# Earlier rounding of x for two chunks, later weight differences, in a linear-attention and ternary feed-forward kernel

**Profiler page.** One profiled execution on the slowest core, in us unless ns is written; L12 is line 12 of the kernel. 1 busy time (PEld: TensorE's weight loads), 2 busy tenths in 40 slices (PEclk: granted clock), 3 DMA queues, 4 the chain that ended last, 5 costly groups with the idle time before them and its releaser, 6 DMA issues.

```text
span 1946.1 us, 40448 instructions; the slowest of 8 cores (1927.9 to 1946.1 us)
## 1 busy us (share of the span) xinstructions
PE 1874.4 (96%) x14882; PEld 1025.9 (53%) x14882; DVE 1211.4 (62%) x1838; ACT 945.4 (49%) x1261; POOL 378.3 (19%) x476
## 2 busy tenths in 40 slices
PE   5899998999999889999999999999999999999997
PEld 5576776767776534444444444444444444444443
DVE  0465756878887768965655655656556556556553
ACT  1566676677777533343443444435334434444340
POOL 2011111332221174211110211211111112112110
PEclk9899999999999889999999999999999999999999
DMA  9989998688776533346366365364562652644636
GB/s 147 257 246 290 251 282 246 203 245 259 230 214 185 173 103 78 82 135 152 95 166 134 84 161 133 107 162 111 139 152 91 170 132 86 162 123 116 152 79 191
DMA packets 246145, 317.38 MB, mean 163 GB/s; under 512 B 176960, under 2 KB 185280, under 8 KB 241856
## 3 DMA queue, kind: packets, MB, share of 16 engines
q1 hardware_dynamic: 210720, 192.62, 37.9%
q0 software_dynamic: 34944, 121.65, 23.8%
q10 hardware_dynamic: 288, 0.52, 0.1%
HBM read 251.82 MB, written 37.75 MB: 149 GB/s over the span
## 4 chain that ended last, share of the span: by engine, by line
PE 91%; DMA 4%; DVE 2%; issue 2%; ACT 0%; SPq 0%; POOL 0%; DVEq 0%; POOLq 0%; ACTq 0%
PE pb L857 25%; PE pb L949 16%; PE pb L673 11%; PE pS L857 8%; PE pb L686 5%; PE pb L787 5%; PE pb L797 3%; PE pD L949 3%; PE pS L949 3%; PE pD L857 2%; DMA wk_sb<-wk 2%; PE pb L720 2%; PE pb L916 1%; PE pb L763 1%; DMA s1x<-s_hbm 1%
## 5 line engine op out<-in xcount | busy, mean ns | idle before, releaser
L949 PE MATMUL pb<-ring,hqT 128*128 128x512 fp8e4 x1408 | 391.0, 379 | 0.0
L609 POOL TENSOR_TENSOR ht<-ht,hq 128x512 f32<-128x512 f32 x112 | 141.7, 1265 | 476.9 <-ACT hq L1515 476.9
L857 PE MATMUL pb<-wgs,xA 128*128 128x512 fp8e4 x896 | 230.0, 379 | 0.0
L949 PEld LDWEIGHTS pb<-ring,hqT 128*128 128x128 f16 x1408 | 137.7, 98 | 166.9 <-issue 3.1
L1536 ACT ACTIVATE ht<-ht,cons,qm 128x1024 f32<-128x1024 f32 x128 | 148.5, 1230 | 97.1 <-DVE qm L1228 90.6
L1173 DVE TENSOR_TENSOR ht<-pb,ht 128x512 f32<-128x512 f32 x128 | 88.3, 691 | 141.7 <-ACT ht L1496 98.1
L857 PE MATMUL pb<-wus,xS 128*128 128x512 fp8e4 x672 | 172.5, 379 | 0.0
L1496 ACT ACTIVATE ht<-pb,cons,xsc 128x512 f32<-128x512 f32 x128 | 99.4, 777 | 140.1 <-PE pb L857 103.2
L1236 DVE TENSOR_SCALAR hq<-ht 128x1024 f16<-128x1024 f32 x128 | 87.6, 696 | 121.1 <-DMA hqT<-hq 90.3
L1208 DVE TENSOR_REDUCE amp<-ht 128x1 f32<-128x1024 f32 x128 | 154.9, 1210 | 2.1 <-issue 0.2
L673 PE MATMUL pb<-xTb,wq_sb 128*128 128x128 bf16 x2048 | 125.6, 225 | 20.5 <-DMA wq_sb<-wq 18.6
(11 more groups left out here) (183 smaller groups left out, 3133.2 us busy)
## 6 DMA issues: line engine op xcount, KB each, us to landing
ring<-w_hbm SPq DMA_DIRECT2D x124, 512.0 KB, 4.8
x_c<-x SPq DMA_DIRECT2D x32, 512.0 KB, 8.0
s_hbm<-x_c SPq DMA_DIRECT2D x32, 512.0 KB, 6.6
s1x<-s_hbm SPq DMA_DIRECT2D x32, 512.0 KB, 3.9
r2t<-s_hbm SPq DMA_DIRECT2D x32, 512.0 KB, 5.1
y<-r2t SPq DMA_DIRECT2D x30, 512.0 KB, 2.7
wgs<-wg POOLq DMA_DIRECT2D x12, 1024.0 KB, 20.0
p0in<-wu POOLq DMA_DIRECT2D x24, 512.0 KB, 6.5
```

The costliest lines, as they stand in the source:

```text
L609: eng.tensor_tensor(hsl, hsl, gsc[p % 2], ALU.mult).then_inc(p_m1, 1)
L857: mm = eng.matmul(bank[:], xo[:, x0 + ic * 128:x0 + (ic + 1) * 128], wsb[:, w0 + ic * step:w0 + ic * step + 512], start=first and ic == 0, ...
L949: mm = eng.matmul(bk[r][:], hqT[k][:, kt * 128:(kt + 1) * 128], ring[l % 4][:, wo_:wo_ + 512], start=(kt == 0), stop=(kt == 31))
```

**Starting point.**

| what | value |
|---|---|
| median of 3 runs | 1948.65 us (1945.7 to 1949.04) |
| profiled execution, its own time | 1947.69 us |
| its span on the slowest core (the 8 cores: 1927.9 to 1946.1) | 1946.1 us |
| TensorE busy | 1874.4 us (96%) |
| VectorE busy | 1211.4 us (62%) |
| ScalarE busy | 945.4 us (49%) |
| GpSimd busy | 378.3 us (19%) |
| TensorE busy in 630 to 660, 660 to 690, 690 to 720 us | 23.82, 26.57, 22.98 us of 30 |
| granted clock in these three | 0.91, 0.81, 0.99 |
| POOL busy in 690 to 720 us | 29.19 us of 30 |

**Task.**

```python
# x: (8, 4096, 1024) float32, 16 heads of 64
def _hla(x, W_q, W_k, W_v, W_o):               # second-order linear attention, causal
    def step(carry, qkv):
        S_K, C_QV, G = carry
        k_C = jnp.einsum('bhk,bhkv->bhv', k_t, C_QV)
        G = G + k_t[..., :, None] * k_C[..., None, :]
        S_K = S_K + k_t[..., :, None] * k_t[..., None, :]
        C_QV = C_QV + q_t[..., :, None] * v_t[..., None, :]
        o_t = jnp.einsum('bhk,bhkv->bhv', q_t, jnp.einsum('bhkj,bhjv->bhkv', S_K, C_QV) - G)
    ...
    return out @ W_o

def _weight_quant(w):                          # ternary: -1, 0 or 1 times one scale
    scale = 1.0 / jnp.clip(jnp.mean(jnp.abs(w)), 1e-05)
    return jnp.clip(jnp.round(w * scale), -1.0, 1.0) / scale

def _act_quant(x):                             # 8 bits, one scale for each row
    scale = 127.0 / jnp.clip(jnp.max(jnp.abs(x), axis=-1, keepdims=True), 1e-05)
    return jnp.clip(jnp.round(x * scale), -128.0, 127.0) / scale

def _bitlinear(x, w):
    return jnp.einsum('bsi,oi->bso', _act_quant(x), _weight_quant(w))

x = _layernorm(x + _hla(x, ...))
gate, up = _silu(_bitlinear(x, w_gate)), _bitlinear(x, w_up)     # 1024 -> 4096
x = _layernorm(x + _bitlinear(gate * up, w_down))                # 4096 -> 1024
```

**Change tried.**

- The ternary units are spread over steps 14 to 31 instead of 14 to 30 (18 steps instead of 17). VectorE's last four are placed one by one in step 31, between the residual, the statistics and the products of chunk 0 (`last_units`).
- Units from 72 on use a longer list of input buffers (`P0_LATE`); three more lie in `wq_sb`, and are loaded once all Q products are done.
- x of chunks 0 and 1 is loaded, scaled, rounded and transposed in steps 16 to 22, in memory of its own (`s1_in`, `xq_at`, and `xA`, which no longer lies over attention tiles). That of chunk 2 is loaded from step 30 on, and rounded ahead of chunk 1's second product.
- GpSimd makes all of T3 after the attention is done (before: eleven of sixteen in step 31). VectorE makes T2 two products later, and twelve of T1 instead of eight after the second pair of chunks. The third pair waits for T1, T2 and T4 by quarters.
- In the DMA queue chunk 0's first hidden transposes, load 3 and the transpose of chunk 2 stand ahead of the first pieces of the down weights.

```diff
-    lo, hi = (min(max(k - 14, 0), 17) * 96 // 17 for k in (i, i + 1))
+    lo, hi = (min(max(k - 14, 0), 18) * 96 // 18 for k in (i, i + 1))
+P0_LATE = (0, 1, 2, 3, 4, 5, 0, 1, 2, 3, 4, 5, 0, 1, 8, 9, 10, 2, 3, 0, 1, 8, 9, 10)
...
+        xA = [E(nc.sbuf_tensor(f"xA{i}", [128, D], F16)) for i in range(2)]
...
+        p0ins += [wq_sb.ap().bitcast(F32)[:, k * D:(k + 1) * D] for k in (1, 2, 3)]
+        s1_in = [wus.ap().bitcast(F32)[:, 4096:5120]] * 2 + [s1x[:]] * (NC - 2)
+        xq_at = ([wus.ap().bitcast(F16)[:, o:o + D] for o in (10240, 11264)]
+                 + [xq[c % 2][:] for c in range(2, NC)])
...
-                if i == NC - 3:                       # sync
-                    e.wait_ge(t_Q, 2 * NC)
-                    load(0)
...
-                if i == NC - 3:
+                if i == 16:
+                    load(0)
+                if i == 19:
                     x_T(0)
+                    load(1)
+                if i == 22:
+                    x_T(1)
                 if i == NC - 2:
-                    load(1)
+                    load(2)
...
-            x_T(1)
             attention_done(e)
+            for j in range(4):
+                h_T(0, 0, j)
+            load(3)
+            x_T(2)
             for l in range(4):
                 ring_load(l)
             for k in range(2):
                 r2_load(0, k)
-            load(2)
-            for j in range(4):
-                h_T(0, 0, j)
-            load(3)
-            x_T(2)
             load(4)
...
-                if i == NC - 1:                       # gpsimd
-                    ...
-                    for t in range(5):
-                        make_T3(t)
                 if i >= 1:
                     rsqrt(i - 1)
                 pump(i)
-                if i == NC - 1:
-                    for t in range(5, 11):
-                        make_T3(t)
-
-            for t in range(11, 16):
+            attention_done(e)
+            for t in range(16):
                 make_T3(t)
...
             def p5(n, p):                             # tensor
+                if n == NPL:
+                    e.wait_ge(v_T1, 4 * (p // 2) + 4)
...
-                if n == NPL:
-                    e.wait_ge(v_T1, 16)
-                    e.wait_ge(p_T4, 16)
...
-                if i == NC - 3:                       # vector
-                    e.wait_ge(t_K, 2 * NC)
-                    x_scales(0)
+                if i == NC - 1:
+                    last_units(0, 1)
+                    residual1(i)
+                    stats1(i)
+                    last_units(1, 2)
+                    mul0(0, 4)
+                    normalise1(i)
+                    last_units(2, 3)
+                    mul0(0, 5)
+                    last_units(3, 4)
+                    break
                 if i == NC - 2:
                     mul0(0, 0)
-                    mul0(0, 1)
-                    h_max(0, 0, 0)
                 pump(i)
+                if i == NC - 2:
+                    h_max(0, 0, 0)
+                if i in (17, 20):
+                    x_scales(i // 20)
+                if i in (18, 21):
+                    x_round(i // 21)
...
             h_max(0, 0, 1)
-            x_scales(1)
-            mul0(0, 4)
-            residual1(NC - 1)
-            stats1(NC - 1)
-            mul0(0, 5)
-            normalise1(NC - 1)
-            h_max(0, 0, 2)
-            x_round(1)
             mul0(0, 6)
+            h_max(0, 0, 2)
+            x_scales(2)
             mul0(0, 7)
...
                 if p == 0:
                     h_round(0, 0, 2)
                     h_round(0, 0, 3)
-                if p in (1, 5):
-                    x_scales(2 + p // 4)
-                if p in (3, 7):
-                    x_round(2 + p // 4)
-                make_T2(p)
+                    x_round(2)
+                if p == 3:
+                    x_scales(3)
+                if p == 5:
+                    x_round(3)
+                if p >= 2:
+                    make_T2(p - 2)
...
-                    for t in range(8, 16):
+                    for t in range(4, 16):
                         make_T1(t)
```

More of the change, by code:

```diff
@@ L171, in build_program @@
         d_x, d_s1 = sems("d_x", 3), sems("d_s1", 3)
-        d_p0, d_w8 = sems("d_p0_", 2 * NP0), sems("d_w8_", 8)
+        d_p0, d_w8 = sems("d_p0_", 2 * NP0 + 3), sems("d_w8_", 8)
         d_ps = sems("d_ps", NPS)
@@ L240, in build_program @@
         p0lo = E1(nc.sbuf_tensor("p0lo", [128, D], BF16))
-        p0acc = E1(nc.sbuf_tensor("p0acc", [128, 48], F32))
         p0sum = E1(nc.sbuf_tensor("p0sum", [128, 3], F32))
@@ L267, in build_program @@
         xq = [E2(nc.sbuf_tensor(f"xq{i}", [C, D], F16)) for i in range(2)]
[L268 to L271, removed]
+        hq = [E2(nc.sbuf_tensor(f"hq{i}", [C, 1024], F16)) for i in range(4)]
         ht = [E2(nc.sbuf_tensor("ht0", [C, INNER], F32))]
@@ L278, in build_program @@
         wT4 = E2(nc.sbuf_tensor("wT4", [128, 16 * D], FP8))
-        hq = [E2(nc.sbuf_tensor(f"hq{i}", [C, 1024], F16)) for i in range(4)]
+        xS1 = E2(nc.sbuf_tensor("xS1", [128, 512], F16))
+        xS2 = E2(nc.sbuf_tensor("xS2", [128, 512], F16))
+        xS4 = E2(nc.sbuf_tensor("xS4", [128, 512], F16))
         hqT = [E2(nc.sbuf_tensor(f"hqT{i}", [128, INNER], F16)) for i in range(2)]
@@ L302, in build_program @@
                    for t in (wgs, wus) for k in range(4)][:NPS]
+        p0acc = xA[1].ap().bitcast(F32)[:, 0:48]
         p0ins = [t[:] for t in p0in] + [t.ap().bitcast(F32)[:, o:o + D] for t in (wus, wgs)
                                         for o in (6144, 7168)]
+        p0ins += [wq_sb.ap().bitcast(F32)[:, k * D:(k + 1) * D] for k in (1, 2, 3)]
         p0w8 = [wgs[:, 16384 + b * D:16384 + (b + 1) * D] for b in range(8)]
+        s1_in = [wus.ap().bitcast(F32)[:, 4096:5120]] * 2 + [s1x[:]] * (NC - 2)
+        xq_at = ([wus.ap().bitcast(F16)[:, o:o + D] for o in (10240, 11264)]
+                 + [xq[c % 2][:] for c in range(2, NC)])
         NSQ = sum(on_act(u) for u in range(96))
@@ L317, in p0_buf @@
         def p0_buf(u):
-            return u % (2 * NP0) if u < 72 else u % NP0
+            return u % (2 * NP0) if u < 72 else P0_LATE[u - 72]
         def p0_uses(u):
@@ L341, in w8_room @@
             if u >= 64:
+                e.wait_ge(d_xop[0], 16)
+                e.wait_ge(d_xop[1], 16)
                 for m in range(32):
@@ L345, in w8_room @@
                 for m in (69, 70, 71):
+                    e.wait_ge(*unit_done(m))
+            if u >= 88:
+                for m in (81, 82, 83):
                     e.wait_ge(*unit_done(m))
@@ L393, in load @@
                 e.wait_ge(d_s1[c % 3], 16 * (c // 3 + 1))
-                eng.dma_start(out=s1x[:], in_=s1_hbm[c * C:(c + 1) * C, :]
+                if c >= 2:
+                    e.wait_ge(t_Q, 2 * NC)
+                eng.dma_start(out=s1_in[c], in_=s1_hbm[c * C:(c + 1) * C, :]
                               ).then_inc(d_s1l, 16)
@@ L405, in x_T @@
                 eng.dma_start(out=xA[k].ap().rearrange("p (b t) -> p b t", b=8),
-                              in_=xq[k][:], transpose=True).then_inc(d_xop[k], 16)
+                              in_=xq_at[c], transpose=True).then_inc(d_xop[k], 16)
             def ring_load(l):
@@ L537, in unit_load @@
                     e.wait_ge(*sum_done(45))
+                if p0_buf(u) > 7:
+                    e.wait_ge(t_Q, 2 * NC)
                 wi, b, ss = unit_of(u)
@@ L543, in unit_out @@
             def unit_out(u):
+                if u >= 32 and not p0_next(u):
+                    return
                 e.wait_ge(*unit_done(u))
@@ L557, in pump @@
                     for u in range(2 * NP0):
+                        unit_load(u)
+                if i == NC - 3:
+                    for u in (86, 87, 88):
                         unit_load(u)
@@ L620, in gpsimd @@
                         sum_load(k)
-                if i == NC - 1:
-                    e.wait_ge(t_V, 2 * NC)
-                    e.wait_ge(t_K, 2 * NC)
-                    for u in (93, 94, 95):
-                        e.wait_ge(*unit_done(u))
-                    for t in range(5):
-                        make_T3(t)
                 if i >= 1:
@@ L888, in p6 @@
                 e.wait_ge(s_b, 8 * (n - NPL) + p + 1)
+                if n == NPL:
+                    e.wait_ge(v_T2, 4 * (p // 2) + 4)
                 product(SETS[(p + n) % 2]["b"], xS2, 0, wT2, at_T(p), 1024, t_p6, False)
@@ L896, in p4 @@
                 e.wait_ge(v_d, 8 * (n - NPL) + p + 1)
+                if n == NPL:
+                    e.wait_ge(p_T4, 4 * (p // 2) + 4)
                 product(SETS[(p + n) % 2]["b"], xA[1], 512, wT4, at_T(p), 1024, t_g1, False)
@@ L1065, in pump, with last_units @@
                 for u in quants_at(i):
+                    if i == NC - 2 and u == quants_at(i)[2]:
+                        mul0(0, 1)
                     if not on_act(u):
                         unit_q(u)
```

(56 more changed lines are left out.)

**Effect.** Change in run time: -0.55%.

| what | before | after |
|---|---|---|
| ratio of the times | 1 | 0.9945 (95% interval 0.9928 to 0.9961) |
| profiled execution, its own time | 1947.69 us | 1939.52 us |
| its span on the slowest core | 1946.1 us | 1938.0 us |
| VectorE busy | 1211.4 us | 1218.0 us |
| GpSimd busy | 378.3 us | 385.0 us |

The ratio times the median of before, 1948.65 us, is 1937.9 us: 10.7 us faster, with an interval of 7.6 to 14.0 us. (Three of the changed kernel's executions and one of the kernel before, in which one die was granted a lower clock, are left out of it; the changed kernel's others took 1933.34 to 1939.52 us.)

The account below looks back on a forecast made before the run. TensorE's path was taken to set the end, with some 26 us to be had in waits and lower clock. A gain of 19.5 less about 3 gave 16.5 us saved: 1932 us, range 1923 to 1943 us.

Parts of the forecast that it names:

- The waits and the lower clock that go away, 16 us, and 3 to 4 us more in VectorE's lighter queue, 19.5 in all: On TensorE's path between about 636 and 760 us: early x removes waits and lower clock, 19.5 us gained before give-back.
- 4.4, 5.9 less 1, most of 5.7, and 5 us: Parts of the 16 us: TensorE's waits of 4.4, 5.9 but for about 1, most of the additions' 5.7, 5 of clock.
- The added work in steps 16 to 22 hides: In steps 16 to 22: the added work should cost nothing, as TensorE sets the pace there.
- The last units make products 6 and 7 of chunk 0 wait 2 to 4 us: Between chunk 0's products: the last four VectorE ternary units may make products 6 and 7 wait 2 to 4 us.
- Behind chunk 0 VectorE, busy 26.53 of 30 us already, becomes the limit: Behind chunk 0: VectorE becomes the limit, chunk 1's scales and rounding coming as its products want banks freed; no separate size.
- GpSimd's sixteen differences slow VectorE in that stretch: Behind chunk 0: all sixteen GpSimd differences now fall there and slow VectorE's; no size given.
- Four fewer VectorE differences ahead of the third pair ease it by 5 us: Ahead of the third pair of chunks: VectorE makes four fewer differences, easing it by 5 us.
- The transposed chunk 3 still comes 2 us late: At chunk 3: its transposed x still arrives 2 us late.
- Net give-back 3 us: Over the path behind the attention: about 3 us of the 19.5 gained is given back, leaving 16.5 us saved.
- The way to slower: 20 us of new waits: VectorE falls behind; TensorE loses 20 us in waits and lower-clock restarts against 16 gained, about 1953 us; slower had chance 0.06.

**Why the prediction was right in its direction and its main gain, and short in what is given back.**

The main cause of the outcome: x of chunks 0 and 1, rounded and transposed ahead of time, takes away TensorE's waits between the attention and the feed-forward products. With the ternary units, their buffers and VectorE's T1 and T2 put back as they were, and twelve of GpSimd's weight differences made before the attention is done (eleven in the kernel before), the kernel ran at 0.9913 of the time before (0.9899 to 0.9927), 17.0 us faster. (The smaller moves of the change that stayed in, in the DMA queue and in VectorE's order, were not tried apart from it.) The later ternary units and the later weight differences on GpSimd gave back what lies between this and the 0.9945 of the whole change, 6.2 us by the ratios.

- *The waits and the lower clock that go away, 16 us, and 3 to 4 us more in VectorE's lighter queue, 19.5 in all.* The mechanism and the total were right. With early x and the rest put back the path from the last K product to the first down product fell from 167.2 to 148.0 us, by 19.2: 17.3 up to chunk 1's second pair, 1.9 behind it. In the changed kernel the waits on the transposed x are gone (6.6 us in the mean of the 8 cores before), and those on the attention's residual additions fell from 10.5 us to 1.1. That the total came so near is partly luck: the terms as the prediction words them (4.4, 5.9 less 1, most of 5.7, and 5 us) add up to over 17 us and not to 16.
- *The added work in steps 16 to 22 hides.* Right. To the last K product TensorE took 616.8 us instead of 618.7; other kernels with the same early x took 614.3 to 618.2. The two early roundings took 0.69 us each.
- *The last units make products 6 and 7 of chunk 0 wait 2 to 4 us.* Too small. The wait was 4.4 us, and the sixteen matmuls behind it took 6.0 us instead of 3.8, at the lower clock (granted 0.66 of full speed over 690 to 700 us). With the units back in 17 steps and in their old buffers the stretch from the attention's last output product to chunk 1's second pair was 17.5 us instead of 24.3. The prediction had charged lower clock to the old waits and not to the new ones.
- *Behind chunk 0 VectorE, busy 26.53 of 30 us already, becomes the limit.* It did, but not for the reason read. That row is of 750 to 780 us, where chunks 2 and 3 run; over chunk 1's own products, 720 to 750 us, VectorE was busy 22.57 us before and 28.01 after. Nor is it chunk 1's x that is scaled and rounded there, as the change had moved that to steps 20 and 21: it is chunk 0's hidden values and x of chunk 2. And with GpSimd's work cut short, VectorE nearly kept up with the same list (one wait of 1.0 us was left).
- *GpSimd's sixteen differences slow VectorE in that stretch.* Named, but given hardly any price: this is the step that failed. The terms that had a number (3 us for the units, 2 for chunk 3, less 5 for the third pair) cancel, so that the net of 3 us was all there was for it and for VectorE's limit together. The differences ran without a break from 697 to 732 us, and each rounding of 128x1024 beside them took 2.1 us instead of 0.7. Chunk 1's banks came free behind four of these and one of 2.5 us, and TensorE waited 3.6 and 3.6 us. With each of the sixteen cut to 256 words in place of 1024 values, and nothing else changed, the stretch from chunk 1's second pair to the first down product fell from 89.7 to 80.7 us. The price could have been read from the trace before: there the normalisation of x took 2.42 us beside these differences and 0.80 elsewhere.
- *Four fewer VectorE differences ahead of the third pair ease it by 5 us.* Not seen. Once most of GpSimd's differences were out of the way VectorE kept up with the old number (83.7 us from chunk 1's second pair to the first down product, where the run with the new number took 83.4), and the twelve behind it cost the third pair 0.7 us (47.7 instead of 47.0; 47.1 with the old order).
- *The transposed chunk 3 still comes 2 us late.* It did not: TensorE waited for no transposed x. Whether that is due to its earlier load or to VectorE's delays before it was not tried.
- *Net give-back 3 us.* It was 12.3 us by the stretches: 19.2 gained by early x less 6.9 kept (7.6 from the last K product to the first down product, less 0.7 in the third pair; all means of the 8 cores). By the ratios it was 6.2 us; the two kernels' intervals, about 3 us to either side, and the slowest core's other delays leave room between these numbers, and no run here narrows it. Hence 10.7 us where 16.5 was forecast, and 1937.9 us where 1932 was.
- *The way to slower: 20 us of new waits.* Its mechanism was the right one, at 9 to 12 us: the waits alone grew by 8.8 us in the mean of the 8 cores (4.4 for the unit, 4.4 for chunk 1's banks), and the give-back by the stretches is 12.3. It came nearest with most of GpSimd's differences made early and the units left in step 31: a wait of 11.8 us, and a ratio of 0.9971.

How far VectorE and GpSimd hold each other up is a rule of the Trainium skill, "SBUF — State Buffer", section "Who interferes with whom": "A DVE instruction with at most one SBUF input, outside the 2-port perf modes, does not contend with GpSimd", while an instruction in a 2-port mode, or one with two SBUF inputs beside a GpSimd instruction that reads SBUF, does, and the one that issues second blocks until the first is done. The durations agree: beside T3 the roundings (0.69 to 2.1 us) and T2's additions of two SBUF tiles (1.22 to 2.5 and 3.0 us) are stretched, and the reductions (1.21 us) and the multiplications with one input in PSUM (0.68 us) are not. That the roundings run in a 2-port mode no run here shows by itself.

**What to carry to other kernels.**

Price each instruction in a critical queue by its duration beside what will run on the other engine, not by its duration alone: moving GpSimd work onto a stretch that VectorE feeds cost 6 to 9 us here with no change in VectorE's own list (89.9 and 83.4 us with twelve of T3 behind and ahead, 89.7 and 80.7 with all cut short). Work that is to fill a gap would rather belong beside the VectorE instructions that are not slowed by it (here reductions and those with an input in PSUM) than beside roundings and ternary units; no run tried such a placement. When several parts change together, undo each alone and all but one: here making T3 early by itself lengthened the path from the last K product to the first down product (165.6 us against 159.6), and with the units moved as well it shortened it (152.9 against 159.9).

**What the runs showed of the hardware that was not expected.**

A unit's second instruction on VectorE, which reads two SBUF tiles, took 2.83 us beside GpSimd's T3 and 1.28 without it; its first, from 0.75 to 2.49 us; the normalisation from 0.81 to 2.42 us. GpSimd's own operations are stretched less: sixteen T3 in a row took 34.68 us, 2.2 us each, and a T4 beside VectorE's long operations 2.8 us each (8.34 for three) where one alone took 2.01.
